# Attention with 64-wide heads: VectorE's mask and minimum move ahead of its division, and its copy of the weighted tokens replaces ScalarE's

## What was changed

On VectorE, in each unit `q`, `least(q + 2)` (mask and minimum) comes ahead of `weigh(q + 1)` (reciprocal and division); before it came after it. This holds for both layers. In layer 0 `copy_pv` (weighted tokens from PSUM to SBUF) leaves ScalarE and is done by VectorE, as it already was in layer 2. The copy there is the function of the same name, `nc.vector.tensor_copy` in place of `nc.scalar.copy`.

```diff
 @block.scalar
-                def copy_pv(t, q):
-                    act.wait_ge(pv_ready.sem, pv_ready.at(t, q + 1))
-                    nc.scalar.copy(uT[:, q % 4, :, :].rearrange("p b k -> p (b k)"), po[:, 0:TU * P])\
-                        .then_inc(pv_used.sem, 1)
-
...
                         if q + 2 < NQ or not last:
                             exp(t2, q2)
-                        if NS == 1:
-                            if q >= 1:
-                                copy_pv(t, q - 1)
-                            elif not first:
-                                copy_pv(t - 1, NQ - 1)
-                    if last and NS == 1:
-                        copy_pv(t, NQ - 1)
...
 @block.vector
                 def group(t, u, first, last):
                     for q in range(NQ):
-                        if q + 1 < NQ or not last:
-                            weigh(*after(t, q + 1))
                         if q + 2 < NQ:
                             least(t, u, q + 2)
                         elif not last:
                             least(t + 1, 1 - u, q + 2 - NQ)
-                        if NS == 2:
-                            if q >= 1:
-                                copy_pv(t, q - 1)
-                            elif not first:
-                                copy_pv(t - 1, NQ - 1)
+                        if q + 1 < NQ or not last:
+                            weigh(*after(t, q + 1))
+                        if q >= 1:
+                            copy_pv(t, q - 1)
+                        elif not first:
+                            copy_pv(t - 1, NQ - 1)
...
                     if last:
-                        if NS == 2:
-                            copy_pv(t, NQ - 1)
+                        copy_pv(t, NQ - 1)
                         update_x(t)
```

## The program it belongs to

```python
# layer 0: 128 keys per sequence, masked
q = x @ Wq.T
k, v = jnp.split(context @ Wkv.T, 2, axis=-1)         # then split into 16 heads
sim = jnp.einsum('bhid,bhjd->bhij', q, k) * SCALE
sim = jnp.where(mask[:, None, None, :], sim, max_neg)
attn = jax.nn.softmax(sim, axis=-1)
out = jnp.einsum('bhij,bhjd->bhid', attn, v)
return out.transpose(0, 2, 1, 3).reshape(B, Nq, HEADS * DIM_HEAD) @ Wout.T + b_out
...
# layer 2: 256 keys per sequence (context and x, both normed), no mask
kv_input = jnp.concatenate([x, lat], axis=1)
...
attn = jax.nn.softmax(jnp.einsum('bhid,bhjd->bhij', q, k) * scale, axis=-1)
out = jnp.einsum('bhij,bhjd->bhid', attn, v)
return out.transpose(0, 2, 1, 3).reshape(b, m, heads * dim_head) @ Wout
```

## Baseline

| what | value |
|---|---|
| median of three runs | 3098.19 us (3095.72 to 3099.5) |
| the profiled execution, its span in the trace | 3104.75 us, 3103.2 us |
| exponentials of layer 0 start, first and last | 34.8 and 577.4 us |
| exponentials of layer 2 start, first and last | 1631.5 and 2448.4 us |
| layer 0, 30 to 580 us: busy PE, DVE, ACT; granted clock | 513.17, 299.32, 407.32 us; 0.98 |
| layer 2, 1632 to 2450 us: busy PE, DVE, ACT; granted clock | 797.48, 529.02, 489.92 us; 1.00 |
| VectorE, one unit of 128 x 512: mask, minimum, division | 684, 686, 694 ns |
| reciprocal of the sums, layer 0 | 178 ns |
| ScalarE in layer 0: copy of weighted tokens L867, of transposes L863, of projections L847/L849 | 564, 586, 598/580 ns |
| ScalarE in layer 0: four exponentials of a unit, from 299.99 to 301.55 us | 1.56 us |
| TensorE in layer 0, scores of two units at 300.26 and again at 308.15 us | 1.16 us each |
| norm of the next group in layer 0, VectorE: L109, L114, L117, L130, four each but L117 | 278, 156, 170, 341 ns |
| update of x, L943, once in a group | 742 ns |

### One profiled run, no edit

How to read it: one execution, slowest core, us unless ns; L and a number is a source line. 1 busy time by engine, 2 the same in 40 slices (tenths; PEclk the granted TensorE clock), 3 DMA queues, 4 the chain that set the end, 5 groups by cost and what they waited for, 6 DMA issues and landing times. The chain is left out here.

```text
span 3103.2 us, 55978 instructions
## 1 busy us (share of the span) xinstructions
PE 2649.5 (85%) x18914; PEld 2181.1 (70%) x18914; DVE 1884.5 (61%) x5284; ACT 1611.7 (52%) x4191; POOL 544.8 (18%) x549
## 2 busy tenths in 40 slices
PE   6999999657999995799929999999999746999967
PEld 4777777425888884799917777777777524888857
DVE  4555555696778783344416666665666796666644
ACT  4777777554544441344406556555656454554521
POOL 0000000000032234011145123312300000011115
PEclk9999999757999995899959999999999856999979
DMA  5333336000010000777643102221100000000016
GB/s 220 140 139 141 140 156 256 14 0 11 9 35 20 24 28 30 225 215 217 198 149 85 66 10 76 76 93 42 15 1 1 1 0 11 15 14 18 15 59 184
DMA packets 111805, 244.43 MB, mean 79 GB/s; under 512 B 14849, under 2 KB 53536, under 8 KB 111404
## 3 DMA queue, kind: packets, MB, share of 16 engines
q1 hardware_dynamic: 82204, 206.16, 18.8%
q0 software_dynamic: 29328, 34.77, 4.6%
HBM read 97.08 MB, written 144.70 MB: 78 GB/s over the span
## 5 line engine op out<-in xcount | busy, mean ns | idle before, releaser
L729 PEld LDWEIGHTS L_turned<-ident,L_prob 128*128 128x128 f32 x1536 | 185.6, 141 | 183.6 <-issue 172.0
L756 PE MATMUL L_acc<-L_vo,L_uT 128*128 128x128 f32 x2048 | 296.5, 280 | 0.1
L1689 ACT COPY L_probT<-L_turned 128x512 f32<-128x512 f32 x256 | 150.1, 586 | 253.3 <-PE L_turned L1566 252.9
L1556 PE MATMUL L_scores<-L_Kx,L_QT 128*128 128x128 f32 x2048 | 278.6, 280 | 3.0 <-ACT L_Kx L1682 3.0
L704 PE MATMUL L_proj<-L_kvT,near 128*128 128x512 f32 x512 | 275.5, 621 | 4.3 <-ACT L_QT L847 2.1
L932 DVE TENSOR_TENSOR L_prob<-L_prob,L_rs 128x512 f32<-128x512 f32 x384 | 266.4, 694 | 13.1
L1556 PEld LDWEIGHTS L_scores<-L_Kx,L_QT 128*128 128x128 f32 x2048 | 267.1, 197 | 10.2 <-DVE L_prob L1779 4.1
L756 PEld LDWEIGHTS L_acc<-L_vo,L_uT 128*128 128x128 f32 x2048 | 264.2, 196 | 12.7 <-issue 12.4
L1577 PEld LDWEIGHTS L_pv<-L_V,L_probT 128*128 128x128 f32 x2048 | 255.4, 196 | 19.9 <-DVE L_on L1794 15.4
L857 ACT ACTIVATE L_prob<-L_scores,L_mn 128x256 f32<-128x256 f32 x512 | 240.7, 481 | 54.5 <-DVE L_mn L925 54.5
L863 ACT COPY L_probT<-L_turned 128x512 f32<-128x512 f32 x384 | 225.1, 586 | 82.7 <-PE L_turned L729 82.0
(11 more groups left out here) (386 smaller groups left out, 5363.9 us busy)
## 6 DMA issues: line engine op xcount, KB each, us to landing
moe_rows_out<-zeros SPq DMA_DIRECT2D x8, 5376.0 KB, 28.1
moe_rows_in<-zeros SPq DMA_DIRECT2D x8, 4608.0 KB, 14.1
top_rows_in<-zeros SPq DMA_DIRECT2D x8, 4352.0 KB, 15.6
L1f_w_up<-in_L_w SPq DMA_DIRECT2D x79, 256.0 KB, 3.0
L1f_w_dn<-in_L_w SPq DMA_DIRECT2D x79, 256.0 KB, 3.4
L1f_xs<-moe_rows_in SPq DMA_DIRECT2D x79, 144.0 KB, 2.2
moe_rows_out<-L1f_ys POOLq DMA_DIRECT2D x79, 128.0 KB, 3.4
L3f_xs<-top_rows_in SPq DMA_DIRECT2D x23, 272.0 KB, 2.8
```

What stands on the lines that cost most here:

```text
L729: ins = nc.tensor.transpose(pt[:, i * P:(i + 1) * P], prob[:, q % 4, i * P:(i + 1) * P], c.ident[:, :])
L756: ins = nc.tensor.matmul(acc[:, b * P:(b + 1) * P], uT[:, q % 4, i, :], vo[:, 2 * m + h, :], start=False, stop=m == M - 1 and h == 1, skip ...
L1556: ins = nc.tensor.matmul(bank[:, b * P:(b + 1) * P], QT[:, u, j, b * P:(b + 1) * P], Kx[:, u, r, b * P:(b + 1) * P], start=mask_row is Non ...
```

## On the chip

New time over old: 0.9927, so faster.

| | before | with the change |
|---|---|---|
| median | 3102.32 us (6 runs, 3095.72 to 3107.82) | 3081.94 us (6 runs, 3070.37 to 3084.23) |
| ratio, 95% interval | | 0.9927 [0.9905, 0.9949] |
| span of the profiled execution | 3103.2 us | 3080.9 us |
| layer 0, first to last start of an exponential | 542.6 us | 503.6 us |
| layer 2, the same | 816.9 us | 808.4 us |

By the ratio the kernel is 0.73% faster, which is 22.6 us of the 3098.19 us that the forecast started from. The profiled spans differ by 22.3 us. Three stretches make up nearly all of that: layer 0 gains 39.0 us, layer 2 gains 8.5 us, and layer 3's attention, where not a line was changed, loses 26.2 us (39.0 + 8.5 - 26.2 = 21.3). Elsewhere small differences nearly cancel: layer 1's attention takes 4.2 us longer (386.4 against 382.2) and the stretch from there to layer 2 takes 5.0 us less (496.3 against 501.3).

A forecast was written before the change was run, and what follows sets the result against it. The prediction took layer 0 to be bound by a ScalarE-VectorE loop of 3.95 us a unit, then by TensorE at about 3.9; layer 2 already by TensorE. 3098 - 43 + 3 = 3058 us, 8 times in 10 between 3036 and 3080.

The forecast's parts named there:

- A loop of exponential, division, mask and minimum sets layer 0's pace: Layer 0: ScalarE's exponential and VectorE's reciprocal, division, mask and minimum form a loop of 3.95 us a unit, cut by the swap.
- TensorE becomes the limit: Layer 0 after the swap: TensorE needs 3.67 us a unit, about 3.9 expected with VectorE's norm, gaining 43 us.
- VectorE's copy of 512 columns costs 0.69 us and fits: Layer 0: VectorE's added copy estimated at 0.69 us, so VectorE needs 2.93 us a unit, about 3.3 with norm and gaps.
- The whole gain of layer 0 was put down to the swap: Layer 0: cutting the loop gains 0.34 x 128 = 43 us; ScalarE's lost 0.56 us copy only lowers its need to 2.74.
- Layer 2 loses about 3 us: Layer 2, TensorE already busy: 0.69 us ahead of a division that 14 transposes wait for; perhaps 3 us more, at most 10.
- No term for the rest of the kernel: Whole kernel: the sum 3098 - 43 + 3 holds terms for layers 0 and 2 only.
- The strongest rival: Layer 2: later division makes TensorE wait 0.3 us every unit, 77 us more, total 3132 us; slower by over 0.2%: 0.04.
- the earlier start: Layer 3's attention: follow-up rival that starting earlier, not code, costs its 26 us; about 344 us predicted; no chance given.
- the denser work before it: Layer 3's attention: follow-up rival that denser preceding work causes the loss; 344 us predicted with 62 memsets; no chance given.

## Looking back

### Why the prediction was right about the sign and too high in the gain

The outcome is a gain of 22.6 us, by the ratio of 0.9927. In the profiled executions layer 0 gained 39.0 us (542.6 to 503.6) and layer 2 gained 8.5 (816.9 to 808.4), mainly because the swap (mask and minimum ahead of the division) took VectorE's mask and minimum out of a loop with ScalarE's exponential: the swap alone gained 30.2 and 7.9 us there. Of that, 26.2 us were given back in layer 3's attention (318.2 to 344.4), because the added VectorE instructions shifted the code of a later loop, at whose two returns to its head VectorE then stood for 3.75 and 3.85 us. Sixty-six idle memsets in the old kernel made the same loss (344.1 us in layer 3, total 1.0065 [1.0046, 1.0084] of before), and 62 in the changed kernel took it away (318.1 us, total 0.9835 [0.9802, 0.9867]). With the swap alone, which adds no instruction, layer 3 kept its 318.1 us and the total was 0.9866 [0.9831, 0.9901], better than the whole change.

The forecast was 3058 us (3036 to 3080). The ratio, applied to the 3098.19 us that it started from, gives 3075.6 us, near the range's upper end; the median itself, 3081.94 us, lies just above it. That the 3075.6 lies inside owes something to luck: layer 2 came out 11.5 us better than its forecast loss of 3 us, and without that error layer 3's loss of 26.2 us would have carried the result to 3087.

- **A loop of exponential, division, mask and minimum sets layer 0's pace: right.** Before, the exponentials stood 3.94 to 3.95 us apart. With only the copy moved and the old order kept they still stood 3.94 us apart. With only the order swapped two units took 7.46 us, 3.73 each.
- **TensorE becomes the limit, at about 3.67 us a unit by its own work and 3.9 with what holds it up: right.** The terms as the prediction lists them add up to 2.78 us; 3.67 counts the 0.89 us of eight products twice, for the product with the tokens and for the output projection, as a unit has both. TensorE paces at 3.73 us, and a quiet group of 16 units (one that nothing further delays) takes 63.4 us, 3.96 a unit, of which TensorE is busy for 61.95. The forecast gain of 43 us in layer 0 was measured as 39.0.
- **VectorE's copy of 512 columns costs 0.69 us and fits: right.** It took 691 ns, and VectorE waits for TensorE's products ahead of it (42.4 us between 36 and 536 us).
- **The whole gain of layer 0 was put down to the swap: wrong in part.** The swap alone gained 30.2 us, the copy alone 24.9, both 39.0. The forecast counted the 0.56 us that leave ScalarE, but not what they do in the two long units of a group (one where TensorE does the bias and two units of the output projection at once, one where ScalarE has extra copies to make), which fall from 5.63 and 5.98 us to at most 4.3 and 5.6 with the copy moved alone, nor that TensorE's granted clock was below 1.00 in four of six groups before (mean 0.95 to 0.98) and in one after. With either part done, a quiet group is shorter: 66.8 us before, 65.0 with the copy moved, 64.2 to 64.3 with the order swapped, 63.4 with both. The two gains overlap and don't add: 30.2 + 24.9 would be 55.1.
- **Layer 2 loses about 3 us: wrong in sign.** The term was about right in itself: the wait of the transposes' weight loads for the division grew from 11.3 to 14.9 us, and 2.5 us at the transposes themselves came new. What was left out is that the minimum comes sooner for ScalarE (its wait fell from 51.6 to 11.6 us) and that TensorE no longer waits for VectorE's copy (5.1 us before, no such row after; 8.1 us at that product's weight loads, whose releaser is not named, went as well). The stage became 8.5 us shorter, 7.9 with the swap alone and 0.8 with the copy moved alone, so the swap is the cause. How each wait adds to the gain was not told apart.
- **No term for the rest of the kernel: the step that failed most.** The sum has no term for any other stage, and no line of those was touched. Layer 3's attention lost 26.2 us. VectorE stood for 3.75 us at the end of the loop, TensorE for 3.52 behind it, and then the granted clock fell to 0.50 and stayed there for 23.9 us though TensorE was nearly always busy; the same came again one turn of the loop later, with 20.5 us at the low clock. For the same matmuls TensorE was busy 19.9 us longer (302.39 to 322.27); the other 6.3 us are standstill.
- **The strongest rival, 0.3 us of waiting in every unit of layer 2 (77 us), did not come.** The waits for the division there were the 14.9 and 2.5 us just told.

Two rivals for the loss fell. It isn't the earlier start: with the swap alone layer 3 started 33 us earlier and took 318.1 us, and in the old kernel with idle memsets it started 5.8 us later and took 344.1. It isn't the denser work before it: the changed kernel with 62 memsets has the same dense layers and no loss. That the placement of VectorE's code decides is shown by six kernels at three placements: with 0 or 128 instructions more ahead of the loop it takes 318 us, with 66 more 339 to 344. That VectorE stood for instruction loads is an inference: three of them fall into each standstill (13 in this attention, 4 before), and none falls at the returns before. How the placement decides was not read from the chip, and no other shift was run.

### What to carry to other kernels

When one engine has two steps in a loop with a second engine, as VectorE's minimum and division with ScalarE's exponential here, the step whose data are ready early goes ahead of the one that waits for the second engine. The gain ends where the next engine's own work sets the pace, so that engine's work per unit is summed first. When instructions are added to or taken from an engine, compare every later loop of that engine in the two traces, count the instruction loads in it, and look at its return to the head: a loss there can come from the code's place, and idle instructions ahead of it tell: here 66 made it and 62 more took it away. Two changes that relieve one stage from two sides are measured one by one, since their gains can overlap; here the swap alone ended faster than both together.

### What was not expected of the hardware

While the same loop of VectorE runs, instruction queue 14 makes 4 or 13 loads in 318 to 344 us, depending on 66 instructions that stand far ahead of it. A packet there is about 8.2 KB (0.97 MB in 118 packets over the whole run before).

A standstill of TensorE of 3.5 us costs much more than itself: the granted clock went from 1.00 to 0.50 at its end and came back only 23.9 us later (20.5 us at the loop's second return), although TensorE was busy in nearly all of that time: in 23.32 of the 24 us from 2708 to 2732. With the copy alone moved it was back after 10.2 us at the first return and after 23.9 at the second. Where the wait at the same place was 0.44 us, the clock stayed at 1.00. The Trainium skill ("TensorE: Matmul & The Clock Gate", The HAM clock gate) has the clock set by how busy TensorE has lately been; the fall behind the standstill agrees, and the slow return shows that busy time in the profile did not bring it back at once.
